# A transformer block with two expert layers: two more stretches of unread columns on TensorE around each routing

**Profile.** The page is one execution under the profiler, slowest core; times in us unless marked ns, Lnnn a source line. Parts: engine busy times, 40 slices in busy tenths (PEclk is TensorE's granted clock), DMA queues, the critical chain, the costliest instruction groups (busy, mean ns, idle before and its releaser), DMA issues.

```text
span 221.8 us, 4199 instructions
## 1 busy us (share of the span) xinstructions
PE 171.5 (77%) x1176; PEld 146.6 (66%) x1176; DVE 122.0 (55%) x485; ACT 87.5 (39%) x239; POOL 76.6 (35%) x104
## 2 busy tenths in 40 slices
PE   6889998717799999999204999426699999999900
PEld 6657677503499999999202587213299999989900
DVE  0867979789224445544239995999312333411345
ACT  2255845547034442222300524129034666665400
POOL 7392000000777300676630000000677505554600
PEclk9999999955569999999855999955559999999955
DMA  5991000003579866770150000003468645630063
GB/s 183 351 427 44 1 0 1 3 0 96 159 198 328 248 173 203 219 235 37 50 199 2 1 1 0 0 0 96 130 184 284 205 149 163 178 104 35 35 186 111
DMA packets 16965, 27.83 MB, mean 126 GB/s; under 512 B 2472, under 2 KB 8368, under 8 KB 16432
## 3 DMA queue, kind: packets, MB, share of 16 engines
q1 hardware_dynamic: 14752, 22.77, 32.2%
q0 software_dynamic: 2048, 4.20, 6.0%
q10 hardware_dynamic: 144, 0.61, 0.8%
HBM read 23.90 MB, written 3.67 MB: 124 GB/s over the span
## 4 chain that ended last, share of the span: by engine, by line
PE 55%; DVE 22%; DMA 12%; issue 5%; ACT 2%; POOL 2%; DVEq 0%; SPq 0%; POOLq 0%
PE bank L1016 24%; PE bank L1031 15%; DMA xblk<-tokens,slot_tok 3%; PE bank L1053 3%; DMA ysel<-answers 3%; DVE stats L539 2%; DMA xin<-x_tok 2%; DVE ysel L783 2%; DMA answers<-ysort,slot_pair 2%; PE bank L1008 2%; PE bank L968 2%; DMA tokens<-xn 2%; PE bank L941 2%; DVE top_i L545 1%; POOL answers L383 1%
## 5 line engine op out<-in xcount | busy, mean ns | idle before, releaser
L1016 PE MATMUL bank<-xT,wcur 128*128 x432 | 62.1, 291 | 1.1 <-issue 1.0
L378 POOL DMA_INDIRECT xblk<-tokens,slot_tok x32 | 30.5, 954 | 88.6 <-DMA tokens<-xn 42.8
L1016 PEld LDWEIGHTS bank<-xT,wcur 128*128 128x128 f32 x432 | 57.1, 206 | 1.6 <-issue 1.6
L383 POOL DMA_INDIRECT answers<-ysort,slot_pair x32 | 31.1, 971 | 38.9 <-DVE ysort L748 37.6
L514 ACT ACTIVATE hidT<-bank,b_sb 128x128 f32<-128x128 f32 x92 | 26.2, 368 | 26.0 <-PE bank L1031 16.7
L769 DVE TENSOR_TENSOR hidT<-act_in,bank 128x256 f32<-128x256 f32 x31 | 13.0, 421 | 28.1 <-PE bank L1031 21.1
L748 DVE SCALAR_TENSOR_TENSOR ysort<-bank,mine,ysort 128x128 f32 x54 | 18.8, 348 | 14.9 <-PE bank L1031 14.5
L1031 PE MATMUL bank<-w_sb,hidT 128*128 x184 | 24.1, 275 | 0.0
L476 ACT ACTIVATE act_in<-bank 128x256 f32<-128x256 f32 x31 | 11.9, 383 | 27.6 <-PE bank L1016 27.6
L1031 PEld LDWEIGHTS bank<-w_sb,hidT 128*128 128x128 f32 x184 | 22.4, 193 | 0.0
L878 PE MATMUL bank<-xnT,ident_wr 128*128 128x256 f32 (+1 forms) x16 | 11.9, 889 | 11.8 <-DVE xin L783 11.8
(11 more groups left out here) (211 smaller groups left out, 273.1 us busy)
## 6 DMA issues: line engine op xcount, KB each, us to landing
wcur<-w SPq DMA_DIRECT2D x54, 256.0 KB, 3.4
wo_sb<-wo SPq DMA_DIRECT2D x2, 1024.0 KB, 8.7
w_sb<-w SPq DMA_DIRECT2D x2, 1024.0 KB
ysel<-answers SPq DMA_DIRECT2D x8, 256.0 KB, 3.5
tokens<-xn SPq DMA_DIRECT2D x4, 256.0 KB, 2.3
col<-cols ACTq DMA_DIRECT2D x1, 600.5 KB, 4.5
xin<-x_tok SPq DMA_DIRECT2D x4, 128.0 KB, 4.4
xblk<-tokens,slot_tok POOLq DMA_INDIRECT x32, 3.6
```

Source lines behind the costliest of these rows:

```text
L378: pool.indirect_dma_start(xblk[:, j, :], None, tokens[m], bass.IndirectOffsetOnAxis(ap=slot_tok[:, j:j + 1], axis=0)).then_inc(blk_in[j], 16)
L383: pool.indirect_dma_start(answers[m], bass.IndirectOffsetOnAxis(ap=slot_pair[:, j:j + 1], axis=0), ysort[:, j, :], None).then_inc(y_out[m] ...
L1016: ins = mm(bank[2 + b % 2][:, c * P:(c + 1) * P], wcur[:, b % WSLOTS, c * P:(c + 1) * P], xT[:, bass.ds(at, 1), :], start=True, stop=True)
```

**Old kernel.**

- time, median of 3 runs (lowest, highest): 222.61 us (221.32, 224.04)
- the profiled execution: its own time, its span: 223.49 us, 221.8 us
- mean granted clock of TensorE over the span: 0.846
- TensorE busy, share of the span: 171.5 us, 77%
- VectorE, ScalarE, GpSimd busy: 122.0, 87.5, 76.6 us
- share of TensorE on the chain that ended last: 55%
- first routing: 256 unread columns behind the slot products, first up-products: from 53.40 us, from 60.15 us
- second routing: the same: from 153.93 us, from 161.47 us
- slices of one us at a granted clock of 0.50: 56 to 64 us, 154 to 167 us
- first slices at full clock behind them: 65 to 66 us, 168 to 169 us (167 to 168: 0.97)

**Computes.**

```python
x = x + attention(ln_c(x))                     # 8 heads, keys from a 2x2 strided convolution
t = tokens(x); t = t + moe0(ln_t(t))           # 16 experts, top 2
x = image(t);  x = x + conv_block(ln_c(x))     # depthwise 3x3, 1x1, both pruned by thresholds
t = tokens(x); t = t + moe1(ln_t(t))           # 8 experts, top 2

def moe0(x):
    top_vals, top_idx = top_k(x @ wg, 2)
    w = softmax(top_vals)
    return sum over e of w[..., e] * ((silu(x @ w0[e]) * (x @ w1[e])) @ wo[e])   # 128 -> 256 -> 128

def moe1(x):
    top_vals, top_idx = top_k(x @ Wr, 2)
    w = softmax(top_vals)
    return sum over e of w[..., e] * (gelu(x @ W1[e] + b1[e]) @ W2[e] + b2[e])   # 128 -> 512 -> 128
```

**Patch.** Behind the slot products 512 unread columns are multiplied where it was 256, and behind the transposes of block 0, in both expert layers, 512 more.

```diff
@@ route(m)
                     ins = mm(bank[5][:, 0:NG], in_slot[:, g, :], pair_in[:, g, :], start=g == 0, stop=g == NG - 1)
                 ins.then_inc(slot_mm, 1)
-                keep_clock(1)
+                keep_clock(2)
                 pe.wait_ge(unit_summed, m + 1)
                 mm(bank[6][0:1, 0:NBLK[m]], unit_sum[:], ident[:, 0:NBLK[m]], start=True, stop=True).then_inc(unit_mm, 1)
                 keep_clock(CLOCK_ROUTE)
@@ experts(m, down), body(i, parts)
                         after(pe, x_copy[m], i, 2)
                         tr(bank[i % 2][:, 0:P], xblk[:, i, :], ident[:]).then_inc(x_tr[m], 1)
+                        if i == 0:
+                            keep_clock(2)
                     if 1 in parts:
```

**Estimate beforehand.** The prediction took the kernel, where the change acts, to be bound by TensorE at half clock. Savings of 2.0 us in the first routing and 1.0 us in the second gave 222.6 - 3.0 = 219.6 us, range 217.4 to 222.4.

**After the run.** Change in run time: -0.7%.

| | before | after |
|---|---|---|
| time, median of 13 executions each | 222.61 us (220.66 to 224.57) | 220.84 us (219.87 to 222.37) |
| ratio, with its 95% interval | | 0.993 (0.9907 to 0.9952) |
| profiled execution: time, span | 223.49 us, 221.8 us | 221.08 us, 219.3 us |
| mean granted clock over the span | 0.846 | 0.882 |

The kernel became 0.7% faster, and the spread of its executions shrank from 3.9 to 2.5 us.

What follows compares the result with a forecast made beforehand.

Steps and rivals of the forecast that it cites:

- fill two pauses: TensorE's pauses before the unit-sum product and behind the first transposes are filled; if the clock is then full, about 2.7 us saved per routing.
- The sum: Both expert layers together: about 2.0 us from the first and 1.0 us from the second, 3.0 us off 222.6 us.
- Second layer, forecast 1.0 us: Second routing: gathered rows come later, some pause stays before the first transposes, early clock rise in half the runs; 1.0 us.
- First layer, forecast 2.0 us: First routing: about 2.7 us from three groups of 0.91 us, less the later unit row and waits; about 2.0 us left.
- The experts behind run on TensorE without slack, so it reaches the end.: Experts after the first units: the whole 3.0 us saved was to reach the kernel's end, giving 219.6 us.
- the 0.4 us that the prediction allowed for waits of the faster units: First expert units: once faster, they may wait some 0.4 us for weights and gathered rows.
- The later unit row: Behind the slot products: 512 columns end 0.2 to 0.3 us after the unit sum is ready, delaying expert row and first unit.
- The strongest way to the other side: Clock stays half; columns behind first transposes delay the second by 0.6 and 0.9 us, unit row 0.2 us later: 224.3 us.
- The likeliest class: Whole kernel: faster by over 1% at 0.57, against within 1% at 0.36 and slower by over 1% at 0.07.

**Why the prediction was right in direction and range, and where its steps failed.**

**The main cause.** The kernel went from 222.61 to 220.84 us because TensorE runs the first expert units at 2.4 GHz instead of 1.2 GHz: the eight up-products of the second layer's first unit take 1.15 us where they took 2.00. The part of the change that the gain hangs on is the stretch of 512 unread columns behind the first transposes. With it alone the kernel took 220.56 us, ratio 0.9896 (0.9847 to 0.9945); with the larger stretch behind the slot products alone (512 columns instead of 256) it took 222.18 us, ratio 0.9984 (0.9955 to 1.0014).

The traces show that these columns keep the clock more than they raise it. With both stretches the clock had risen by the time the columns behind the transposes began, in every layer profiled so: 6.2 to 7.6 us after the start of the slot products, in the changed kernel at 58.4 and 157.4 us against columns from 58.43 and 158.34 us. With the columns behind the transposes alone it rose during them in one layer and 0.6 us before them in the other. Why it came that early there, 8.5 and 7.9 us after the slot products began and not 12.4 us or more as in most layers without added columns, is not shown. In the one such layer where it rose early by itself, 7.9 us after, it also stayed; it was lost in both layers of the execution with the larger stretch behind the slot products alone.

The change was to fill two pauses, and the prediction asked only whether the clock would be full when the units start. The step that failed here is that it treated both fillings as one, saw the one behind the transposes mainly as a cost, and did not ask whether a clock once risen would stay. With the larger stretch behind the slot products alone the clock did rise early, at 59.0 and 158.0 us, but TensorE then paused 1.19 us and 0.36 us in the first layer and 2.07 us and 0.86 us in the second for gathered rows, and the granted clock was back at 0.50 from about 62.4 us and 161.4 us on. The columns behind the transposes fall into the first of these pauses. The Trainium skill, in "TensorE: Matmul & The Clock Gate", section "What's actually happening", puts it as "the default state is throttled, and activity releases the throttle". The trace of the changed kernel agrees: the granted clock was 0.50 during the slot products and 1.00 from 59 us on, with TensorE at work in between. The trace with the larger stretch behind the slot products alone shows that the released clock was also lost again where TensorE worked between pauses of at most 2.07 us.

**The sum: 3.0 us were forecast, 222.61 - 220.84 = 1.77 us came.** It was split as 2.0 us from the first layer and 1.0 us from the second. The runs show the reverse.

- *Second layer, forecast 1.0 us, because the early clock was expected in half of the executions only.* With the columns it came every time: in all four profiled executions that have them behind this layer's first transposes, the second layer took 68.08 to 68.30 us. Without any added columns in this layer it took 70.35, 69.84 and 69.09 us, with the clock full about 15.6, 15.0 and 12.4 us after its slot products began. The means differ by 69.76 - 68.14 = 1.6 us, the two profiled executions of before and after by 2.25. With the larger stretch behind the slot products alone, where the clock was lost and full again only 16.3 us after, it took 70.98 us. The Trainium skill, in the same section of "TensorE: Matmul & The Clock Gate", calls the number of products ahead of the rise "run-variable". The traces agree in kind, with 12.4 to 15.6 us between executions. The gain therefore depends on how late the clock would have risen without the columns.
- *First layer, forecast 2.0 us.* It took 63.31 us in the changed kernel, 62.33 with the transposes' columns alone and 63.09 with the change in this layer alone, a mean of 62.91; without added columns 63.50 and 63.12, a mean of 63.31. That is 0.4 us, or 0.6 against the 63.50 alone, since in the execution of 63.12 us the clock had risen early by itself, before the first unit. Together the means make 2.0 us, near the 1.77 us measured; with so few executions of each kind that is a rough sum.
- *"The experts behind run on TensorE without slack, so it reaches the end."* This is the step that failed in the first layer, together with the 0.4 us that the prediction allowed for waits of the faster units. A lead of 1.5 us was there at block 4 and 0.2 us was left at block 9, so 1.3 us went: the rows of block 6 landed only after 5.34 us, and TensorE waited. In the three other profiled executions with an early clock in this layer and no loads held, 0.7 to 1.25 us of such a lead went between the same blocks. GpSimd issued one gather per 1.25 us in every execution, while SyncE, released by the earlier transposes and up-products, had issued ten weight loads of 256 KB by 66 us instead of eight. With the loads of units 6 to 11 held back, the profiled first layer took 61.63 us instead of 63.31, kept its lead of 1.6 us from block 4 to block 9, and the gathers of blocks 7 and 8 landed in 3.5 us. That the weight loads delay the gathered rows is thus supported by the traces but not by the times: the kernel with held loads took 220.48 us, ratio 0.9919 (0.9891 to 0.9947), too near the changed kernel's 0.993 to tell apart.
- *The later unit row, forecast 0.2 to 0.3 us.* The unit-sum product began 55.31 - 50.85 = 4.46 us after the slot products, and 55.23 - 50.92 = 4.31 before: 0.15 us.
- *The strongest way to the other side, 224.3 us by columns at half clock that hold back the second transposes.* It did not occur. In the changed kernel the columns took 1.02 us at full clock, and TensorE still had 0.41 and 1.56 us to wait behind them. Even where they began at half clock, in the first layer of the kernel with the columns behind the transposes alone, they took 1.56 us and the second transposes began 60.06 - 51.05 = 9.01 us after the slot products, against 59.88 - 50.92 = 8.96 before.

The likeliest class was missed too: faster by over 1% had the chance 0.57, and the change brought 0.7%.

**What to carry to other kernels.**

When unread work is added to bring TensorE's clock up, put some into the last pause before the work that needs the clock, so that a clock once risen is not lost there; here 512 columns in the last wait were worth 1%, and 256 more columns one wait earlier nothing that could be measured, though they too brought the clock up early. No run put equal amounts into both places, so the place is shown by the trace, in which the clock rose and was lost again, and not by the times alone. Then ask what feeds the work that is sped up, and what it triggers: here it had weight loads issued earlier, gathered rows landed later, and a lead of 1.5 us at the start of a layer was all but gone five steps later. And size a gain of this kind against several traces of the kernel before, since the time at which the clock rises by itself moves from one execution to the next, and it can fall elsewhere too: two profiled executions ran part of the attention at half clock, ahead of where this change acts, and came to the first slot products about 2 us later.

**What was not expected of the hardware.**

The granted clock fell although TensorE was never idle for long: with the larger stretch behind the slot products alone it was 1.00 from 60 to 62 us, with TensorE busy 0.72 and 0.64 of those two stretches, then 0.72 and 0.50. In the second layer of the changed kernel it stayed at 1.00 through a pause of 1.56 us. The clock can also rise while TensorE stands idle: in the kernel with the added columns in the second layer alone, it rose at about 60.65 us, in the first layer, inside a pause of 1.34 us that ended at 61.74; with the columns behind the transposes alone it did the same in the second layer, at about 158.5 us, inside a pause of 0.98 us. What exactly decides the moment of either change was not isolated here.
